# Expert tiles: the hidden layer's last 48 columns turned together, and the tokens' places by a scan

### What does this kernel compute?

```python
# mixture of experts: D = 128, H = 176, E = 8 experts, the best K = 2 of them per token
scores = jax.nn.softmax(xf @ gate_w.T, axis=-1)
_, idx = lax.top_k(scores + gate_b, K)
w = jnp.take_along_axis(scores, idx, axis=-1)
rw = jnp.zeros((T, E)).at[jnp.arange(T)[:, None], idx].add(w)
h = silu((einsum('td,edh->teh', xf, w1) + b1) * (einsum('td,edh->teh', xf, w3) + b3))
y = einsum('te,ted->td', rw, einsum('teh,ehd->ted', h, w2) + b2)
return y + _expert(xf, sw1, sb1, sw3, sb3, sw2, sb2)      # the shared expert, the same form

# attention: HID = 256, QK = 128
v, gate = halves of silu(xn @ W_hidden + b_hidden)
q, k = two scaled and shifted copies of silu(xn @ W_qk + b_qk)
out = (square(relu(q @ k.T / n)) @ v * gate) @ W_out + b_out

x = x + 0.5 * moe(layernorm(x)); x = x + attention(layernorm(x)); x = x + 0.5 * moe(layernorm(x))
```

### What does the change do?

The hidden layer of a tile is kept as three blocks of 128 columns instead of four: the first 128 columns of each half, and one block that holds the last 48 columns of both halves, each with its column of ones and zeros up to 64. Three turns replace four. The down products of both halves read the third turned block in common; the lower part of w2 is stored twice, once with zeros in the second half's 64 rows and once with zeros in the first half's. The activation becomes two instructions, and the lower part of w2 is written by four copies where it was one. For the places, VectorE scans the selection along a batch's eight tiles of tokens, and one product of ones with the scan replaces seven; the triangle holds 0 and -1 instead of 1 and 0, and the scan's last column replaces the sum that `red` held.

```diff
-W_UL, W_A, W_B, EW = UP, 2 * UP, 2 * UP + D, 2 * UP + 2 * D
+W_UL, W_A, W_B, EW = UP, 2 * UP, 2 * UP + D, 2 * UP + 3 * D
...
-        hs = [sb(f"hs{k}", [P, 2, 2 * P]) for k in range(2)]
-        ht = [sb(f"ht{k}", [P, 2 * ST]) for k in range(2)]
+        hs = [sb(f"hs{k}", [P, 3 * P]) for k in range(2)]
+        ht = [sb(f"ht{k}", [P, 3 * P]) for k in range(2)]
...
+        def by_tile(t):
+            return t[:].rearrange("p (e t) -> p t e", e=E)
...
-                    mm(u.t[:, 0:KT * E], tri[:], sel[:], start=True, stop=False)
+                    mm(u.t[:, 0:KT * E], tri[:], by_tile(sel), start=True, stop=False)
...
-                    for t in range(KT - 1):
-                        last = mm(u.t[:, (t + 1) * E:KT * E], ones[:],
-                                  sel[:, t * E:(t + 1) * E].unsqueeze(1).to_broadcast([P, KT - 1 - t, E]),
-                                  start=False, stop=(t == KT - 2))
+                    pe.wait_ge(upto_done, i + 1)
+                    last = mm(u.t[:, 0:KT * E], ones[:], by_tile(upto), start=False, stop=True)
...
-                    use["ht", n] = turn(take_turn(f), hs[n % 2][:].rearrange("p k w -> p (k w)"), 4)
+                    use["ht", n] = turn(take_turn(f), hs[n % 2], 3)
...
-                        mm(tile(u.t, k), tile(ht[n % 2], 2 * k), wd[:, bass.ds(w + W_A, D)], start=True, stop=False)
-                        last = mm(tile(u.t, k), tile(ht[n % 2], 2 * k + 1), wd[:, bass.ds(w + W_B, D)],
+                        mm(tile(u.t, k), tile(ht[n % 2], k), wd[:, bass.ds(w + W_A, D)], start=True, stop=False)
+                        last = mm(tile(u.t, k), tile(ht[n % 2], 2), wd[:, bass.ds(w + W_B + k * D, D)],
                                   start=False, stop=True)
...
-                    for k, at in enumerate((W_A, W_B)):
+                    down = wd[:, 0:E * EW].rearrange("p (e w) -> p e w", w=EW)
+                    for k in range(2):
                         act_fn(tile(sd, k), downs(k, E, 1)[:, 0, :], ACT.Copy, scale=0.5)
-                        last = act_fn(wd[:, 0:E * EW].rearrange("p (e w) -> p e w", w=EW)[:, :, at:at + D], downs(k, 0, E), ACT.Copy, scale=0.5)
+                    act_fn(down[:, :, W_A:W_A + D], downs(0, 0, E), ACT.Copy, scale=0.5)
+                    for k in range(2):
+                        mine, other = slice(64 * k, 64 * k + 64), slice(64 - 64 * k, P - 64 * k)
+                        at = W_B + k * D
+                        act_fn(down[mine, :, at:at + D], downs(1, 0, E)[mine], ACT.Copy, scale=0.5)
+                        last = act_fn(down[other, :, at:at + D], downs(1, 0, E)[other], ACT.Copy, scale=0.0)
...
-                    act_fn(ht[n % 2][:], u.t[:], ACT.Copy).then_inc(u.free, 1)
+                    act_fn(ht[n % 2][:], u.t[:, 0:3 * P], ACT.Copy).then_inc(u.free, 1)
...
-                    act_fn(hs[n % 2][:, :, 0:H], u3[n % 3][:], ACT.Silu).then_inc(hs_done, 1)
+                    whole, rest = hs[n % 2][:, 0:2 * P], hs[n % 2][:, 2 * P:3 * P]
+                    act_fn(two(whole), u3[n % 3][:, :, 0:P], ACT.Silu)
+                    act_fn(two(rest)[:, :, 0:BROWS], u3[n % 3][:, :, P:H], ACT.Silu).then_inc(hs_done, 1)
...
-                    v.tensor_scalar(te(sel[:]), rk, 2.0, None, ALU.is_lt).then_inc(sel_done, 1)
+                    v.tensor_scalar(by_tile(sel), rk, 2.0, None, ALU.is_lt).then_inc(sel_done, 1)
                     dve.wait_ge(sel_done, i + 1)
-                    v.tensor_reduce(red[:], sel[:].bitcast(F32).rearrange("p (t e) -> p e t", e=E), AX.X, ALU.add)\
-                        .then_inc(*route.up())
+                    v.tensor_tensor_scan(upto[:], const[:, K_STEP:K_STEP + KT * E], sel[:].bitcast(F32), 0.0,
+                                         ALU.mult, ALU.add).then_inc(upto_done, 1)
...
-                    dve.wait_ge(route.sem, route.n)
+                    dve.wait_ge(upto_done, i + 1)
                     dve.wait_ge(u.full, u.filled)
+                    red = upto[:].bitcast(F32).rearrange("p (e t) -> p e t", e=E)[:, :, KT - 1]
...
-                             np.triu(np.ones((P, P), np.float32), 1), np.ones((P, P), np.float32),
+                             np.triu(np.ones((P, P), np.float32), 1) - 1, np.ones((P, P), np.float32),
...
+                             np.tile((np.arange(KT) > 0).astype(np.float32), (P, E))], axis=1)
```

More of the change, by code:

```diff
@@ L42 @@
 K_ID, K_MARGIN, K_TRI, K_ONES, K_E, K_J = 0, P, P + E * E, 2 * P + E * E, 3 * P + E * E, 3 * P + E * E + E
-NCONST = K_J + NTMAX
+K_STEP = K_J + NTMAX
+NCONST = K_STEP + KT * E
 class Group:
@@ L296, in build @@
         sel = sb("sel", [P, KT * E], F32R)
-        red, carry = sb("red", [P, E]), sb("carry", [P, E], F32R)
+        upto = sb("upto", [P, KT * E], F32R)
+        carry = sb("carry", [P, E], F32R)
         w12 = [sb(f"w12_{i}", [P, 2 * KT]) for i in range(2 * B)]
@@ L369, in build @@
         xn_done, xna_done, xh_done, lg_done, sl_done = (sem(k) for k in ("xn_done", "xna_done", "xh_done", "lg_done", "sl_done"))
+        upto_done = sem("upto_done")
         sel_done, carry_done, idx_done, tab_done, row_done = (
@@ L988, in prep @@
                             dve.wait_ge(before.full, before.filled)
-                        v.tensor_copy(carry[:], red[:]).then_inc(carry_done, 1)
+                        v.tensor_copy(carry[:], red).then_inc(carry_done, 1)
                     else:
                         dve.wait_ge(carry_done, i)
-                        v.tensor_tensor(carry[:], carry[:].bitcast(F32), red[:], ALU.add).then_inc(carry_done, 1)
+                        v.tensor_tensor(carry[:], carry[:].bitcast(F32), red, ALU.add).then_inc(carry_done, 1)
                     dve.wait_ge(u.free, u.freed)
@@ L1208, in _ @@
             for k in range(2):
-                gp.memset(hs[k][:, :, H + 1:2 * P], 0.0)
-                last = gp.memset(hs[k][:, :, H:H + 1], 1.0)
+                rest = two(hs[k][:, 2 * P:3 * P])
+                gp.memset(rest[:, :, BROWS + 1:64], 0.0)
+                last = gp.memset(rest[:, :, BROWS:BROWS + 1], 1.0)
             last.then_inc(init_done, 1)
@@ L1374 @@
     consts = np.concatenate([np.eye(P, dtype=np.float32), np.repeat(margin, P, axis=0),
-                             np.triu(np.ones((P, P), np.float32), 1), np.ones((P, P), np.float32),
+                             np.triu(np.ones((P, P), np.float32), 1) - 1, np.ones((P, P), np.float32),
                              np.repeat(np.arange(E, dtype=np.float32).reshape(1, E), P, axis=0),
-                             np.repeat(np.arange(NTMAX, dtype=np.float32).reshape(1, NTMAX), P, axis=0)], axis=1)
+                             np.repeat(np.arange(NTMAX, dtype=np.float32).reshape(1, NTMAX), P, axis=0),
+                             np.tile((np.arange(KT) > 0).astype(np.float32), (P, E))], axis=1)
     wo = arr(L0_attn_W_out).reshape(2, P, D).transpose(1, 0, 2).reshape(P, 2 * D)
```

### What does the profiler show before the change?

The page is one execution under the profiler, slowest core; times in us unless marked ns, Lnnn a source line. Parts: engine busy times, 40 slices in busy tenths (PEclk is TensorE's granted clock), DMA queues, the critical chain, the costliest instruction groups (busy, mean ns, idle before and its releaser), DMA issues.

```text
span 1230.3 us, 20503 instructions
## 1 busy us (share of the span) xinstructions
PE 1040.1 (85%) x6064; PEld 857.0 (70%) x6064; DVE 742.5 (60%) x2321; ACT 550.2 (45%) x948; POOL 501.3 (41%) x524
## 2 busy tenths in 40 slices
PE   2677599989998899999999999999979889999100
PEld 2566589989998666667676767666669789999000
DVE  5787777655676655867565748564465564576322
ACT  2221245556665454453545454444345555666000
POOL 1276544440675365504040404050413130576576
PEclk9787799999999999999999999999989999999555
DMA  9211223343553111100000101110113233565222
GB/s 368 78 48 46 95 74 101 100 145 104 147 157 102 48 43 39 35 5 31 3 33 1 35 1 39 48 35 1 34 50 98 80 110 112 149 179 155 81 85 73
DMA packets 74282, 97.41 MB, mean 79 GB/s; under 512 B 14273, under 2 KB 62402, under 8 KB 73794
## 3 DMA queue, kind: packets, MB, share of 16 engines
q1 hardware_dynamic: 57794, 62.53, 15.6%
q0 software_dynamic: 16384, 33.59, 9.6%
HBM read 46.77 MB, written 49.28 MB: 78 GB/s over the span
## 4 chain that ended last, share of the span: by engine, by line
PE 75%; DVE 9%; issue 6%; POOL 5%; DMA 2%; ACT 2%; SPq 1%; POOLq 0%; DVEq 0%; ACTq 0%
PE accs L607 18%; PE rp L447 6%; PE rp L449 5%; PE rp L448 5%; POOL yg L1247 5%; PE rp L557 4%; PE rp L558 4%; PE rp L559 4%; PE m L453 3%; PE accs L574 3%; PE rp L500 3%; PE accs L575 3%; PE rp L501 3%; PE accs L453 3%; PE rp L547 3%
## 5 line engine op out<-in xcount | busy, mean ns | idle before, releaser
L1223 POOL DMA_INDIRECT xs<-xn,idx x256 | 253.7, 991 | 481.3 <-DVE idx L1001 407.6
L1247 POOL DMA_INDIRECT yg<-ys,row x256 | 244.0, 953 | 241.9 <-DMA ys<-yo 137.8
L607 PE MATMUL accs<-ua,vf 128*128 128x512 f32 x512 | 236.3, 593 | 0.0
L607 PEld LDWEIGHTS accs<-ua,vf 128*128 128x128 f32 x512 | 95.6, 190 | 82.3 <-issue 75.7
L1100 DVE TENSOR_TENSOR es_l<-rp,es_h 128x256 fp32r<-128x256 f32 x156 | 65.9, 422 | 128.1 <-ACT u L740 120.0
L803 ACT ACTIVATE ua<-rp 128x1024 f32<-128x1024 f32 x64 | 65.5, 1023 | 142.9 <-PE rp L449 134.5
L557 PE MATMUL rp<-wb,es_h 128*128 x312 | 116.7, 374 | 6.1 <-issue 5.4
L1129 DVE SCALAR_TENSOR_TENSOR X<-yg,w,X 128x128 f32<-128x128 f32 x256 | 78.5, 348 | 68.1 <-DMA yg<-ys,row 65.9
L733 ACT ACTIVATE es_h<-rp 128x256 fp32r<-128x256 f32 x156 | 59.7, 383 | 98.3 <-PE rp L559 91.8
L558 PE MATMUL rp<-wb,es_l 128*128 x312 | 102.4, 328 | 0.0
L559 PE MATMUL rp<-wb,es_h 128*128 x312 | 102.2, 328 | 0.0
(11 more groups left out here) (189 smaller groups left out, 2419.1 us busy)
## 6 DMA issues: line engine op xcount, KB each, us to landing
xld<-xs SPq DMA_DIRECT2D x156, 128.0 KB
ys<-yo SPq DMA_DIRECT2D x156, 128.0 KB
X<-x SPq DMA_DIRECT2D x8, 512.0 KB, 16.2
xs<-xn,idx POOLq DMA_INDIRECT x256
xs<-zero SPq DMA_DIRECT2D x32, 128.0 KB
yg<-ys,row POOLq DMA_INDIRECT x256
out<-X SPq DMA_DIRECT2D x16, 256.0 KB
xs<-zero SPq DMA_DIRECT2D x4, 896.0 KB, 14.8
```

What stands on the lines that cost most here:

```text
L607: last = mm(acc[k].t, vf[:, cut], half(ua[m % 2], s), start=(j == 0), stop=(j == KT - 1))
L1223: gp.indirect_dma_start(out=xs[g.k], out_offset=at, in_=tile(xn[xn_no(i)], t), in_offset=None)\
L1247: gp.indirect_dma_start(out=yg[:, at % 4, q, j, :], out_offset=None, in_=ys[g.k], in_offset=place)\
```

### What were the times without the change?

| what | value |
|---|---|
| time, median of 3 runs | 1233.58 us (1230.71 to 1236.65) |
| the profiled execution | 1232.34 us, span 1230.3 us |
| TensorE busy | 1040.1 us, 85% of the span |
| VectorE busy | 742.5 us, 60% |
| ScalarE busy | 550.2 us, 45% |
| GpSimd busy | 501.3 us, 41% |
| the chain that ended last | TensorE 75%, VectorE 9%, issue 6%, GpSimd 5% |

### Faster or slower?

The kernel now needs 1.3% less time.

The changed kernel takes 1217.26 us (median of 4 runs, 1211.22 to 1218.07), the kernel before beside it 1232.14 us (1229.56 to 1236.65). The ratio is 0.9865, with a 95% interval from 0.982 to 0.9909: about 15 us faster, 11 to 22 by the interval. The profiled execution took 1217.71 us, with a span of 1215.7 us.

A forecast was written before the change was run, and what follows sets the result against it. The prediction took TensorE to bound the kernel in the two expert stages, where the change acts most. It summed 1233.6 - 15 - 5 + 2 to 1212, then said 1216 us because of waits, range 1208 to 1228.

The forecast's parts named there:

- The turn: Expert stages: each of 156 tiles loses one turn of 0.11 us, nine in ten paced by TensorE; 15 us gained.
- The places: Products of ones: six of seven go, 0.65 us less for each of 16 batches; 10 us in all, 5 counted.
- half of these fall in attention: Of the 10 us from fewer products, half were placed in attention, where TensorE has no gaps.
- The scan behind the products: Places outside attention: the last product now waits for VectorE's scan, which before could run beside the products.
- ScalarE stays just under TensorE: Per tile: ScalarE's work rises from 1.93 to 2.01 us, against about 2.4 us on TensorE.
- Two us for the weight copies at the start: Start: three more weight copies, an estimated 3 us of ScalarE, mostly fall into waits; 2 us counted lost.
- The strongest way to no gain: Tiles: ScalarE's longer round sets the pace, the turn's 0.11 us returns as TensorE waits; 1236 us with the start's copies.
- the 4 us that it then set aside for waits: Whole kernel: the stated sum of 1212 us was raised to 1216 us for waits on VectorE and loads.

### Why was the prediction right?

The main cause: TensorE paces the tiles of the two expert stages, and the change takes one turn of 0.11 us from each of 156 tiles. With the turns changed alone the kernel took 1222.03 us beside 1235.58 us for the kernel before: 13.5 us less (11.4 to 15.4). A tile in a packed stretch went from 2.52 to 2.41 us. With a fourth, unread turn put back into each tile of the changed kernel it took 1226.44 us, and the tile 2.51 us again, although ScalarE kept its shorter copy.

The executions also show something that the medians hide: within a kernel the longer ones have the lower mean granted clock of TensorE. With the fourth turn put back they go from 1222.94 us at 0.935 to 1231.92 us at 0.927, about 1.1 us for 0.001. Each of these kernels has executions at 0.927:

| kernel | at a mean clock of 0.927, us | all its executions, mean clock |
|---|---|---|
| before | 1234.59, 1234.65 | 0.923 to 0.929 |
| turns changed alone | 1222.12 | 0.926 to 0.931 |
| places by the scan alone | 1231.63 | 0.927 to 0.935 |
| changed kernel, fourth turn put back | 1231.92 | 0.927 to 0.935 |
| changed kernel | 1217.71 | 0.923 to 0.932 |
| changed kernel, copy of 512 columns | 1217.66 | 0.927 to 0.932 |

Compared so, the turns are worth some 12.5 us, the scan some 3 us and both 17 us, a turn put back costs 14 us, and the longer copy nothing. These are one or two executions each, good to a microsecond or so, and the changed kernel's was measured before the others. A straight line of one slope through all 37 executions (0.9 us for 0.001) estimates 12 us for the turns, 4 for the scan, 19 for both and 15 for the turn put back. Whether the scan had a part in the higher clocks of the two kernels that have it with four turns, or chance alone, is not shown.

- **The turn, forecast at 15 us: right.** The forecast took nine tiles in ten as paced by TensorE. 156 times 0.11 us are 17 us; 13.5 us were measured with the turns alone, 12 to 12.5 at an equal clock, so it is nearer to three quarters. The rest went where the forecast said some would, into waits for VectorE: with both parts of the change TensorE's busy time in the expert stages fell by 19.3 us and the stages by 13.7 us, and TensorE's idle time rose by 5.6 us, of which 3.3 us are seen as longer waits in slots where VectorE also routes and combines.
- **The places, forecast at 5 us of a possible 10: right in kind; whether too small is not shown.** With the scan alone, and four turns as before, the kernel took 1228.35 us beside 1235.58 us; by the ratio 7.8 us, between 4.8 and 10.7, but 3 to 4 us at an equal clock. Six products fewer are 0.65 us of TensorE for a batch. The forecast's step "half of these fall in attention" counted too few of the batches that can gain: six do, and five more get their places in the expert stages after the tiles have begun, where TensorE is the pace as well. 11 times 0.65 us are 7.2 us at most. Attention shows its part: 464.5 us after the change and 468.0 us with the turns alone, 3.5 us for six batches. For the five batches before the tiles, VectorE has statistics and splits of other batches to make between the selection and the first use of the places, some 3 us (from 70.50 to 73.64 us for the second batch in the kernel before), and no wait for the products is found there, so a shorter product ends none.
- **The scan behind the products: no cost seen.** The scan of 64 columns took 291 ns, the sum that it replaced 273 ns. In the expert stages the triangle's product, the carry's and the scan's follow at 0.11 us from each other.
- **ScalarE stays just under TensorE: right, with more room than was said.** The instructions came out as forecast: 492 ns for the copy, 410 and 273 ns for the two activations. (The forecast's own price for one more instruction, 0.17 us, makes the activation 0.66 us and not the 0.68 it says.) But its sum of 2.01 us for a tile counted the durations in full, and in the trace an instruction that has nothing to wait for starts about 0.1 us before the one ahead ends. After the change ScalarE still waited 0.48 us and 0.23 us in a tile of 2.41 us. With the copy put back to 512 columns, 0.60 us long, the kernel took 1214.75 us and its tile 2.40 us. The Trainium skill's page "ScalarE: Activation LUTs", section "What ACT_TABLE_LOAD costs", gives an instruction with immediate scale and bias as 186 ns and 0.833 ns a column, and says that instructions back to back overlap by about 93 ns. The trace agrees on both: estimates by the page's figures are 399 ns for 256 columns, where 410 ns were measured, and 266 ns for 96, where 273 ns were.
- **Two us for the weight copies at the start: wrong.** ScalarE had three more of them, of about 1.04 us each. They were absorbed whole: its next instruction came no later, and its wait for TensorE ahead of it (the last bracket) became shorter, before and after:

```profile
30.54 1.03 ACT L697 ACTIVATE sa<-rp 128x1024 f32<-128x1024 f32 x1 [5.52 <-PE rp L449]
...
30.46 1.02 ACT L709 ACTIVATE sa<-rp 128x1024 f32<-128x1024 f32 x1 [2.44 <-PE rp L457]
```

  The start did come out 1.5 us longer, but with the turns changed alone, where the copies are the same, the start was 142.9 us beside 144.2 us before.
- **The strongest way to no gain, ScalarE's round as the new pace: it did not come.** The copy put back to 512 columns shows that a further 0.11 us of ScalarE would not have brought it either.

So 1216 us were forecast and 1217.26 us measured. The mechanism was right; that the two lie 1.3 us apart is in part luck. The forecast's sum is added up wrongly: 1233.6 - 15 - 5 + 2 is 1215.6 and not 1212, so the 4 us that it then set aside for waits were no more than the slip, and nothing was set aside. What did go into waits shows in the turn's own term, 1.5 to 3 us smaller than forecast, and the copies cost 2 us less. Four executions, from 1211.22 us at a clock of 0.932 to 1218.07 us at 0.923, place the gain no closer than 11 to 22 us; with the copy of 512 columns, the same work on TensorE gave 20.8 us beside 1235.58 us.

### What carries over to other kernels?

When the engine that paces a round has no gap, the gain of a shorter queue is the removed issue time (0.11 us for each turn here, not the 0.27 us that a turn lasts) times the rounds that it paces; count separately the rounds in which another engine ends the last wait, since there it comes back as idle time (5.6 of 19.3 us here). A cost moved to another engine was free here while that engine's own wait in the round was longer than the cost (0.11 us more of ScalarE beside a wait of 0.48 us), and that wait is to be read from starts in the timeline, not from a sum of durations that overlap. Small products at odd places add up as well: six products of 0.11 us for each batch were worth 3 to 4 us at an equal clock and 7.8 us by the medians, where eleven of the sixteen batches had them, 7.2 us in all, in a queue that paced the kernel. And where two kernels differ by a few microseconds, compare executions at the same granted clock before you explain the difference.

### What was not expected of the hardware?

TensorE's clock falls in places where the engine hardly rests. In attention of the kernel before, TensorE is busy for all of a window of 4 us at a granted clock of 0.61:

```profile
765.00:780.00 15.00, 14.77 (x67) 10.55 (x66) 8.97 (x27) 5.28 (x6) 0.00 (x0) 0.89 0.24 81
771.00:775.00 4.00, 4.00 (x13) 3.17 (x14) 3.32 (x8) 1.42 (x2) 0.00 (x0) 0.61 0.38 131
```

Its timeline there shows what the engine did before:

```profile
769.40 0.25 PE L478 MATMUL m<-gw,xt_h 128*128 128x16 f32 x1 [0.23 <-DVE xt_l L929]
...
771.07 0.26 PE L479 MATMUL m<-gw,xt_l 128*128 128x16 f32 x1
771.18 0.49 PE L447 MATMUL rp<-q_h,k_h 128*128 128x512 f32 x1
771.51 0.40 PE L448 MATMUL rp<-q_h,k_l 128*128 128x512 f32 x1
771.74 0.50 PE L449 MATMUL rp<-q_l,k_h 128*128 128x512 f32 x1
...
772.46 0.63 PE L448 MATMUL rp<-q_h,k_l 128*128 128x512 f32 x1
772.88 0.63 PE L449 MATMUL rp<-q_l,k_h 128*128 128x512 f32 x1
```

A wait of 0.23 us, 16 products of 16 columns each, and then products of 512 columns that start 0.42 us apart, where the first of them start 0.23 us apart: the lower of the clock's two levels, 1.2 GHz, for some 3 us, at a cost of an estimated 1.4 us (seven products, each 0.2 us later). Attention has one such fall before and after the change, and a second follows just behind its end, after the logits of the next batch; so it is with the turns changed alone and with a fourth turn put back into the changed kernel. The kernel before with the scan alone, and the changed kernel with a copy of 512 columns, ran the same products with neither fall, and these two have the shortest attention (462.6 and 462.7 us, beside 464.5 us after and 464.8 us with the fourth turn): 1.9 us that no part of the change explains. The Trainium skill's page "TensorE: Matmul & The Clock Gate", Part 1, says that the moment at which the clock rises under steady work varies from run to run of one kernel. It says so of the rise; whether a fall can fail to come for the same reason, no run here settles.

The clock differs from profile to profile at the start too. Up to the first tile TensorE is busy for some 60% of the time, and the stretch took 142.9 and 144.2 us at a mean clock of 0.83, 145.7 us at 0.82, 147.6 us at 0.80, 150.1 and 150.7 us at 0.78. The four profiles of kernels with the scan have the longer starts (145.7 to 150.7 us), the two without it the shorter ones. Whether fewer products there let the clock fall more often, or it was chance, stays open; it is the same size as the spread of a kernel's runs.
